# Masked cross attention on one Trainium2 core: the weighted sums of four key chunks in one group, and the order of the maxima around them

**Profile.** How to read it: one execution, slowest core, us unless ns; L and a number is a source line. 1 busy time by engine, 2 the same in 40 slices (tenths; PEclk the granted TensorE clock), 3 DMA queues, 4 the chain that set the end, 5 groups by cost and what they waited for, 6 DMA issues and landing times. The chain is left out here.

```text
span 2291.5 us, 54453 instructions
## 1 busy us (share of the span) xinstructions
PE 2096.8 (92%) x22906; PEld 1260.3 (55%) x22906; DVE 1497.6 (65%) x2543; ACT 1110.7 (48%) x2351; POOL 53.5 (2%) x109
## 2 busy tenths in 40 slices
PE   6999999999998699999997798999679999999987
PEld 4667667676676133333334566776425555555553
DVE  4543543544434799999971666666568888888846
ACT  3433433433333288888883122222117777777731
POOL 0000000000000000000000000000000000000000
PEclk9999999999999699999998999999869999999987
DMA  7665655456452434445312113110143344434210
GB/s 264 230 146 162 203 165 169 163 168 209 135 155 109 94 82 102 129 96 152 92 45 82 31 25 73 22 21 14 20 74 74 70 97 84 80 89 91 52 39 32
DMA packets 149813, 237.00 MB, mean 103 GB/s; under 512 B 77482, under 2 KB 91618, under 8 KB 149570
## 3 DMA queue, kind: packets, MB, share of 16 engines
q1 hardware_dynamic: 149570, 233.53, 37.8%
HBM read 151.50 MB, written 79.07 MB: 101 GB/s over the span
## 5 line engine op out<-in xcount | busy, mean ns | idle before, releaser
L1671 DVE TENSOR_REDUCE xa_mxp<-xa_mps 128x1 f32<-128x500 f32 (+1 forms) x1024 | 799.0, 834 | 107.8 <-PE xa_mps L1525 96.4
L1647 ACT ACTIVATE xa_p<-xa_sps 128x448 f32<-128x448 f32 (+1 forms) x1536 | 731.2, 546 | 243.3 <-PE xa_sps L1580 229.7
L1566 PE MATMUL xa_ops<-xa_p,xa_v 128*32 128x224 f32 (+1 forms) x4608 | 314.7, 361 | 3.8 <-issue 0.4
L215 PE MATMUL kv_vps<-kv_whi,kv_chi 128*128 128x256 f16 (+1 forms) x768 | 211.7, 276 | 0.6 <-ACT kv_vout L251 0.2
L215 PE MATMUL kv_vps<-kv_wlo,kv_chi 128*128 128x256 f16 (+1 forms) x768 | 211.6, 275 | 0.0
L215 PE MATMUL kv_vps<-kv_whi,kv_clo 128*128 128x256 f16 (+1 forms) x768 | 211.4, 275 | 0.0
L289 DVE SCALAR_TENSOR_TENSOR kv_klo<-kv_kps,kv_khi 128x500 f16<-128x500 f32 x96 | 65.1, 678 | 218.8 <-ACT kv_khi L242 218.8
L1525 PE MATMUL xa_mps<-fw_kst,fw_qst 104*32 104x500 f16 (+3 forms) x960 | 156.4, 410 | 35.1 <-PEq L43 27.2
L1580 PE MATMUL xa_sps<-fw_qst,fw_kst 50*128 50x224 f16 (+3 forms) x1536 | 178.9, 264 | 3.2 <-ACT xa_p L1647 3.0
L1580 PE MATMUL xa_sps<-xa_qst,xa_kst 50*128 50x224 f16 (+3 forms) x1536 | 175.7, 261 | 5.3 <-ACT xa_p L1647 3.2
L242 ACT ACTIVATE kv_khi<-kv_kps 128x500 f16<-128x500 f32 x96 | 56.4, 587 | 250.1 <-PE kv_kps L205 249.0
(11 more groups left out here) (172 smaller groups left out, 2660.9 us busy)
## 6 DMA issues: line engine op xcount, KB each, us to landing
kv_ctx<-in_ctxT SPq DMA_DIRECT2D x64, 750.0 KB, 8.8
scr_v<-kv_vout SPq DMA_DIRECT2D x32, 824.0 KB, 6.2
scr_k<-kv_khi SPq DMA_DIRECT2D x64, 375.0 KB
xa_v<-scr_v SPq DMA_DIRECT2D x24, 824.0 KB, 5.0
scr_k<-kv_klo SPq DMA_DIRECT2D x32, 375.0 KB
fw_kst<-scr_k SPq DMA_DIRECT2D x32, 281.2 KB, 4.7
xa_kst<-scr_k SPq DMA_DIRECT2D x32, 281.2 KB, 4.7
fw_kst<-scr_k SPq DMA_DIRECT2D x16, 562.5 KB, 6.0
```

The lines of the kernel that those rows point to most:

```text
L215: mm = pe.matmul(self.vps[m % self.NB][0:rows, 0:256], c[:, k, m * CH:m * CH + rows], w[:, k, 256:512], start=(t == 0 and k == 0), stop=(t ...
L1566: mm = pe.matmul(ops[32 * c:32 * c + 32, 0:QG], v[u][0:n, (k * G + 4 * h + c) * VS:(k * G + 4 * h + c) * VS + 32], p[0:n, unit % PR, s * Q ...
L1647: nc.scalar.activation(p[0:rows, n % PR, :], sps[n % SR][0:rows, 0:QP], ACT.Exp).then_inc(p_sb, 1)
L1671: return nc.vector.tensor_reduce(dst, src, AX.X, ALU.max)
```

**Timings so far.**

| what | value |
|---|---|
| time, median of three | 2292.29 us |
| the profiled execution: its own time / its span | 2293.41 us / 2291.5 us |
| from 1900 to 1950 us: TensorE matmuls busy | 50.00 of 50 us |
| from 1900 to 1950 us: VectorE busy | 44.43 of 50 us |
| from 1900 to 1950 us: ScalarE busy | 36.51 of 50 us |
| from 1750 to 2150 us: VectorE waits for maxima fills | 43.6 us in 130 waits |
| from 1750 to 2150 us: output copies of ScalarE, one a half | 26 |
| granted TensorE clock from 1750 to 2150 us | 1.00 |

**Task.**

```python
def _L1_xattn_ref(q, k, v, w_q, w_k, w_v, w_out, mask):
    ...
    scores = jnp.einsum('bghnd,bgsd->bghns', query, key) / D_HEAD ** 0.5
    scores = jnp.where(mask, scores, jnp.finfo(scores.dtype).min)
    attention = jax.nn.softmax(scores, axis=-1)
    out = jnp.einsum('bghns,bgsd->bghnd', attention, value)
    out = out.transpose(0, 3, 1, 2, 4).reshape(b, n, D_MODEL)
    return out @ w_out.T
```

**Change tried.** Before, every odd step ended with the weighted sums of two chunks. Now every fourth step (1, 5 and 9) ends with those of four. The list of fills is put in another order: the nine narrow fills (quad and mid) stand three by three in steps 1, 5 and 9, directly ahead of the weighted sums, and the twelve wide ones (pair) are spread over the other nine steps. The special fill moves from step 3 to step 5, ahead of the three narrow ones there. Banks, rings and all arithmetic stay as they were; the end of the loop has the weighted sums of four chunks left instead of two.

```diff
         if masked:
-            fills = [("pair", 0, 0, 0), ("pair", 0, 0, 1), ("quad", 0, 0, 0), ("quad", 0, 1, 0),
-                     ("pair", 0, 1, 0), ("pair", 0, 1, 1), ("none", 0, 0, 0), ("quad", 0, 2, 0),
-                     ("pair", 0, 2, 0), ("pair", 0, 2, 1), ("mid", 0, 0, 0), ("mid", 0, 0, 1),
-                     ("pair", 1, 0, 0), ("pair", 1, 0, 1), ("mid", 0, 1, 0), ("mid", 0, 1, 1),
-                     ("pair", 1, 1, 0), ("pair", 1, 1, 1), ("mid", 0, 2, 0), ("mid", 0, 2, 1),
+            fills = [("pair", 0, 0, 0), ("quad", 0, 0, 0), ("quad", 0, 1, 0), ("quad", 0, 2, 0), ("pair", 0, 0, 1),
+                     ("pair", 0, 1, 0), ("pair", 0, 1, 1), ("pair", 0, 2, 0),
+                     ("none", 0, 0, 0), ("mid", 0, 0, 0), ("mid", 0, 0, 1), ("mid", 0, 1, 0), ("pair", 0, 2, 1),
+                     ("pair", 1, 0, 0), ("pair", 1, 0, 1), ("pair", 1, 1, 0),
+                     ("mid", 0, 1, 1), ("mid", 0, 2, 0), ("mid", 0, 2, 1), ("pair", 1, 1, 1),
                      ("pair", 1, 2, 0), ("pair", 1, 2, 1)]
-            special, offset = 6, 0
-            STEPS = [range(2 * k, 2 * k + 2) for k in range(11)] + [()]
+            special, offset = 8, 0
+            ends = (0, 1, 4, 5, 7, 8, 12, 13, 15, 16, 19, 20, 22)
+            STEPS = [range(ends[k], ends[k + 1]) for k in range(12)]
...
-                        for f in ((special,) if k == 4 else ()) if last else STEPS[k]:
+                        for f in ((special,) if k == (5 if masked else 4) else ()) if last else STEPS[k]:
...
-                        for back in ((3, 2) if k % 2 == 1 else ()) if masked else (2,):
+                        for back in ((5, 4, 3, 2) if k % 4 == 1 else ()) if masked else (2,):
...
-            for k in (NCH - 2, NCH - 1):
+            for k in range(NCH - (4 if masked else 2), NCH):
                 pv_step(2 * B - 1, B // U - 1, U - 1, 1, k)
```

**Predicted.** TensorE never pauses and three maxima banks bind it to VectorE: a half grows from 15.4 to about 16.6 us, thirty halves plus 36 us, last window plus 4, end 1. Predicted 2330 us, between 2308 and 2344, slower at 0.85.

**After the run.** The edit cost 1.2% of the run time.

The changed kernel takes 2320.05 us (median of four runs, 2318.98 to 2322.34), the kernel before, timed again beside it, 2292.45 us. The ratio is 1.0121 with a 95% interval of 1.0106 to 1.0137: the change costs 28 us. The profiled execution has a span of 2320.4 us against 2291.5 us.

A forecast was written before the change was run, and what follows sets the result against it.

The forecast's parts named there:

- The switches: Masked stage, TensorE: three pairs of switches between wide and narrow work fall away, 0.66 us a half if nothing else binds.
- VectorE runs dry: Masked stage: behind each block of four weighted sums VectorE idles 0.9 to 1.0 us in each cycle of four steps.
- The length of a cycle: Four steps of the masked stage: 5.3 us against 5.26 us before, 6.0 us with the special fill.
- The time to hand a bank back: Maxima banks: the last fill could start only about 0.15 us after the reduction three places before it had ended.
- The last window and the end: Last window, without fills: TensorE waits for ScalarE ahead of each group, plus 4 us; at the end plus 1 us.
- The strongest way to the other side: Masked stage: reductions keep up, only switches count, 30 times 0.66 us come off, kernel 2272 us; chance of faster 0.09.

**Why the prediction was right, and where its terms were off.**

The forecast was slower, 2330 us between 2308 and 2344 us; measured were 2320 us.

The main cause of the loss is that TensorE, while it computes four weighted sums in a row, hands nothing to the other two engines for 1.6 us. The rings between them are too short to bridge that: VectorE has at most three maxima banks to work on, ScalarE four score banks, which is two steps. From the last fill ahead of the block to the first reduction behind it pass 2.65 us (1915.94 to 1918.59 in the changed kernel), and three reductions last 1.8 us. VectorE and ScalarE both run dry and are then behind together, and TensorE waits for both ahead of the next block. With half of each reduction and half of each exponential left out, a half of a window fell from 16.23 to 15.14 us, while either halving alone took only 0.20 us (reductions) or 0.08 us (exponentials); the kernel before gained just 0.14 us from both (15.42 to 15.28 us). So the two queues together cost the groups of four 1.09 us a half, of which 0.95 us are new. That they are too short is shown by less work for each engine; no run made a ring longer.

The second cause is the place of the special fill, which holds the transposes, directly ahead of three narrow ones: the third needs the bank of the transposes, which VectorE gives free only after 0.79 us of small operations. That costs 0.53 us a half, read from the trace of the changed kernel and seen again, with the same size, where only the order of the fills was changed and the sums stayed in pairs (15.93 us a half, 2312.5 us). It was read from traces, not taken away by a run of its own. Against both stands the gain: 0.67 us a half. The balance is 0.95 + 0.53 - 0.67 = 0.81 us, and 0.81 us is what a half grew by. This closes by construction and proves nothing further, since the 0.67 us are themselves the difference of the two kernels with both halved, plus the 0.53 us. Two things stand beside it: the new order with sums in pairs lost 0.51 us, and three pairs of switches at 0.12 us and 0.09 us, as the starts in the traces have them, make 0.63 us.

Over 28 equal halves the 0.81 us make 22.6 us of the 28 us; 4.9 us come in the last three intervals between output copies, and there the cause is ScalarE: with the exponentials halved alone, the last two of them fell by 4.0 us, from 25.6 to 21.6 us (21.5 us in the kernel before).

Point by point:

- The switches. Forecast were 0.66 us a half if nothing else binds, from 0.12 us of fixed part behind the sums and about 0.1 us at the entry. With the two queues out of the way both orders could be compared: 14.61 us (15.14 us less the 0.53 us of the special fill, which no run took away) against 15.28 us, 0.67 us. This term was right, though the prediction gave no rows for its two estimates. The Trainium skill, "TensorEngine Tiling (Array Packing)", section Key Properties, states that a change of the tiling mode drains the engine; the traces agree in that each change costs time: in the changed kernel a fill starts 0.49 us behind the start of the scores where it enters the 32-column form and 0.40 us where it doesn't, and leaving the form costs 0.12 us. Whether the engine drains in that time they don't show.
- VectorE runs dry. Forecast were 0.9 to 1.0 us of idle time in each cycle; the changed kernel shows 0.86 to 0.95 us. Right, for the reason that was given: from the last fill to the next reduction 2.65 us were forecast, and 2.65 us passed.
- The length of a cycle. The prediction called a plain cycle 5.3 us and the special one 6.0 us; they take 5.15 and 5.92 us. The mechanism held, the sum was too large. Its seven fills at 0.59 us and 0.95 us of idle time make 5.1 us, not 5.3 us; and four reductions in 2.43 us are 0.61 us each, not 0.59, which gives 5.2 us. The time to hand a bank back was also taken too long: 0.15 us from the end of the reduction, while in the changed kernel the waiting fill starts 0.02 to 0.05 us behind it (the fourth of the seven reductions ends near 1915.92, the fill starts at 1915.94), so that VectorE has more work left and is dry for 0.86 us where 0.95 us were meant. Together this is 0.37 us a half too much, 11 us over thirty halves. The terms of the prediction add up to 2333 us (2292 + 36 + 5) and not to the 2330 us that it gave; of the 13 us by which the sum missed, these are nearly all.
- What the prediction left out. It named VectorE alone as what binds in the full halves and ScalarE in the last window only. In truth ScalarE held TensorE by 0.27 us ahead of the fourth step in each cycle; it didn't lengthen the sum because VectorE's chain ended at nearly the same time. That this omission cost the forecast nothing is luck. Whoever had sped up VectorE on the strength of the prediction would have been let down: halving its reductions took 8 us off the kernel (2312.3 us), of which 5.5 us lie in the masked stage, while both halvings together took 36 us off that stage. To relieve one of the two short queues leaves most of the loss where it is.
- The last window and the end. Forecast were 4 us for the last window; its two intervals grew by 4.1 us (21.5 to 25.6 us), with the predicted cause, ScalarE. The 1 us forecast for the end isn't seen: behind the last copy the changed kernel took 0.8 us less, within the scatter there.
- The strongest way to the other side, 2272 us from the switches alone, would have needed both queues to keep up. Even with half of the work of both left out the kernel came only to 2280.9 us; the wait behind the special fill was still there, 0.53 us a half or 15 us over 28 halves.

The two halves of the change cost by themselves too: 2328.5 us for the groups of four with the old order of fills, 2312.5 us for the new order with pairs. The new order, narrow fills directly ahead of the sums, is therefore the better companion of the groups: it gives 0.23 us a half back (16.46 to 16.23 us). The old order leaves narrow fills alone among wide ones in two more places, some 0.4 us a half by an estimate of 0.21 us for each pair of switches; the new order gives part of that away again at its special fill.

The Trainium skill, "Perfetto Trace Analysis", section Matmul Optimizations, advises to use all eight PSUM banks for the most parallelism. All eight are in use here in either kernel (three for maxima, four for scores, one for the sums), and the same eight carried 15.42 us in one order and 16.23 us in the other; so the advice is met, and it doesn't decide this case.

**What to carry to other kernels.**

Before work of one kind is put into a longer block on the engine that sets the pace, compare the time that each partner gets nothing with what it has in its ring. The block alone is not that time: here it lasts 1.6 us and three reductions last 1.8 us, which looks enough. But from the last fill ahead of the block to the first reduction behind it pass 2.65 us, since the fill itself, the next scores and the next fill come on top. VectorE was dry for 0.9 us, and the idle time came back as a wait ahead of the next block. Look at every partner: two waits of nearly equal length hide each other, and a test that relieves only one of them shows almost nothing (0.20 and 0.08 us alone, 1.09 us together). A fill whose bank is held by a chain of small operations belongs where at least as much other work follows before its bank is wanted again: with a narrow fill, two sums, scores and a wide fill behind it, in the kernel before, the trace shows no wait for it, and directly ahead of three narrow fills it cost 0.53 us.

**What the runs showed of the hardware.**

- Weighted sums with 32 columns of weights cost 0.75 us for each two chunks and 0.12 us once for the block: 0.87 us to the next scores for two, 1.62 us for four.
- A fill that waits for a bank starts 0.02 to 0.05 us behind the end of the VectorE operation that frees it (1915.94 behind 1915.92, and 1921.09 behind 1921.04, in the changed kernel).
- A TensorE shown as busy for 400 of 400 us still had 0.14 us of waits in each half of 15.42 us: the halved exponentials and reductions took that much off without any change in its own instructions. Starts show it where busy time doesn't (0.47 us from two narrow fills to the sums, 0.43 us with both halved).
- A reduction of 250 values takes 412 ns against 669 ns for 500, and an exponential of 224 columns 355 ns against 571 ns for 448 (means over 1750 to 2150 us of the kernels with both halved and of the changed kernel): halving the columns takes away less than half of the length of an instruction. In a row they overlap: seven reductions of 500 take 4.29 us, so the next starts about 0.60 us behind the one before.
